# Softmax attention inside a larger kernel: values and gate logits from four column groups, turned back by VectorE

## The chip, the cores and the metric

The kernel runs on one core of one Trainium2 chip. The metric is the device time of one execution in microseconds (us). The stage that the change touches runs on all five engines of the core at once: TensorE (PE, with its weight loads shown as PEld), VectorE (DVE), ScalarE (ACT), GpSimd (POOL) and SyncE (SP, which here only issues DMAs).

## The reference

The reference is a chain of six blocks over 16 images of 128 channels and 32x32 pixels: two convolution blocks, softmax attention, a mixture of experts, a decaying linear attention, and a second mixture of experts. The change lies in the attention block and in the gate of the first mixture, which the kernel computes in the same stage. Cut to that:

```python
t = t + _L2_attn_ref(_ln_t(t), Wq, Wk, Wv, Wo)     # t: (16, 1024, 128), f32
t = t + _L2_ffn_ref(_ln_t(t), Wg, bg, ...)

q = (x @ Wq).reshape(b, s, 2, 4, 16)               # 8 heads of 16, in 2 groups
kk = (x @ Wk).reshape(b, s, 2, 16)
v = (x @ Wv).reshape(b, s, 2, 16)                  # Wv: (128, 32)
attn = softmax(einsum('bqkgd,btkd->bkgqt', q, kk) / sqrt(16))
out = einsum('bkgqt,btkd->bqkgd', attn, v).reshape(b, s, 128) @ Wo

logits = einsum('bsd,de->bse', x, Wg) + bg         # Wg: (128, 8)
topk_vals, topk_idx = top_k(logits, 2)
```

So every token of 128 numbers needs 32 numbers of value and, after attention, 8 logits.

## The kernel before, in words

`attention_stage` handles one image (1024 tokens) per pass. `body(n)` is written once for each engine; pass n does the attention of image n, prepares image n+1 (its normalised and transposed tokens, q, k, v, and the row maxima that softmax subtracts) and finishes image n-1 (output projection, second normalisation, gate logits, top 2, rank, and the scatter of the tokens to their experts). Passes run from -1 to 16; passes 3 to 12 are a loop of two passes each. A pass has 32 steps (`STEPS`), each one a quarter of the heads and queries against 128 keys.

In each step TensorE makes four score products (`scores`, L1268, into two alternating halves of `b_ps_s`), the four value products of the step before (`products`, L1278: 32 weight columns each, into the four column groups of `b_ps_o`), and two pairs of score products of which only the row maximum is wanted (`max_unit`, L1257, into two alternating halves of `b_ps_m`). ScalarE takes the exponential of the four scores (L1229). VectorE takes the two maxima (`reduce_unit`, L1018, line L1020). From step 12 on the maxima are those of the next image, so TensorE first waits there for `stacked`, the count of the loads that bring the split q and k parts back from DRAM (L820, L825); these loads start once GpSimd has made the third part of the last k half (`part_three`, L887).

Everything else on TensorE goes, one use at a time, through a single PSUM accumulator `b_ps_x` of 128x512. Which use comes at the end of which step is written out by hand:

```python
FINISH_FILLS = {"wo0": 7, "wo1": 8, "x20": 15, "x21": 16, "logits": 17, "rank": 22}
PREPARE_FILLS = {"xt0": 0, "xt1": 1, "q0": 2, "q1": 3, "k0": 4, "k1": 5, "v": 6, "mt0": MAX_FROM + MAX_HALF}
```

`use_x` (L1291) issues the products of a use on TensorE after `fill` has waited until the use before was read (`x_free`), and then raises `x_ready`. In the step that follows, the reader takes it out: ScalarE through its `read_out` (L1181) between its second and third exponential, or VectorE through its own (L1116) between its two maxima. Projections of q and k are read by both.

The values (`v`, step 6) are eight products on TensorE, one for each 128 tokens: the transposed tokens are the weights (128x128, f32) and `wv` with its 32 columns is streamed (L1317). Token t of a tile so stands on a partition, as `products` wants it. ScalarE copies them into `vs` (L1202), where the second 16 of each 32 columns stay at 1. TensorE needs them at the start of the next pass (`v_done`).

The logits (step 17) are made in the same way with 8 columns of `wg` (L1330). VectorE reads them in `gate` (L1050): it adds the bias (L1055), finds the eight largest of each token (L1062) and their places (L1067). Step 17 on VectorE also scales an output quarter (`scale_out`, L1029: L1034, L1036, L1040).

On GpSimd a pass is: ten scatters of the image before last (L938), each held back to its step, with the four `part_three` between them; `scales` (L857) for the second normalisation, after VectorE's statistics of step 11; the split of the maxima (L906); `normalise` (L869); the rank; and so on. At the stage's start GpSimd clears tiles (from L838) and SP loads the weights (from L786).

Of the kernel before, what the change touches and what calls it, by code (L numbers as in the profile page):

```python
# [13 lines left out]
P = 128  # L14
# [8 lines left out]
E = 8  # L23
# [580 lines left out]
def attention_stage(nc, T, route, slots_in, ident, dram):  # L604
# [3 lines left out]
    with ExitStack() as ctx:  # L608
# [4 lines left out]
        wo = sb("b_wo", [P, KV, C])  # L613
        wg = sb("b_wg", [P, E])
        bg = sb("b_bg", [P, E])
# [52 lines left out]
        loaded = sem("b_loaded")  # L668
        wo_loaded = sem("b_wo_loaded")
        const = sem("b_const")  # L670
        passed = sem("b_passed")
# [113 lines left out]
        def _(sp):  # L785
            sp.dma_start(wq[:], dram["L2_attn_Wq"]).then_inc(loaded, 16)  # L786
            sp.dma_start(wk[:], dram["L2_attn_Wk"]).then_inc(loaded, 16)
            sp.dma_start(wv[:], dram["L2_attn_Wv"]).then_inc(loaded, 16)
            sp.dma_start(wg[:], dram["L2_ffn_Wg"]).then_inc(loaded, 16)
            sp.dma_start(bg[:], dram["L2_ffn_bg"].rearrange("(a e) -> a e", a=1)  # L790
# [46 lines left out]
        def _(pool):  # L837
            pool.memset(wo[:], 0.0).then_inc(wo_zero, 1)  # L838
            pool.memset(mhalf[:], -0.5).then_inc(const, 1)
            pool.memset(eps[:], EPS_T).then_inc(const, 1)  # L840
# [46 lines left out]
            def part_three(dst, rows, m, k, half):  # L887

                n = 4 * m + 2 * k + half
                cols = slice(half * HALF, half * HALF + HALF)  # L890
                wait_apart(pool, part2_done, n + 1, passed)
                nc.gpsimd.tensor_tensor(dst[:, 2, cols], rest[0:rows, half, :], dst[:, 1, cols],
                                        ALU.subtract).then_inc(part3_done, 1)

            def count_earlier(m):
# [46 lines left out]
            def body(n, parity):  # L942
# [14 lines left out]
                for s in range(2 * TILES - SOON):  # L957
                    if earlier_one:
                        paced(n - 2, SOON + s, s)
                    if prepare and s and s <= len(parts):  # L960
                        dst, rows, k, half = parts[s - 1]
                        part_three(dst, rows, n + 1, k, half)
                if finish:
                    scales(n - 1, 1)
# [25 lines left out]
        def _(dve):  # L990
# [51 lines left out]
            def add_out(n, half):  # L1042
# [5 lines left out]
                dve.sem_inc(x_free, 1)  # L1048

            def gate(n):  # L1050

                m = n - 1
                g0 = 7 * m
                dve.wait_ge(x_ready, use(n, "logits") + 1)
                nc.vector.tensor_tensor(  # L1055
                    logits[:], ps_x[:, 0:TILES * E].rearrange("p (t e) -> p t e", e=E),
                    bg[:].rearrange("p (a e) -> p a e", a=1).broadcast_to([P, TILES, E]),
# [58 lines left out]
            def read_out(n, name):  # L1116
                m = n + 1
                if name[:2] == "wo":
                    add_out(n, int(name[2]))
                elif name[0] == "q":  # L1120
                    left_over(q_parts, P, m, 0, int(name[1]), n, name, DK ** -0.5)
                elif name[0] == "k":
                    left_over(k_parts, KV * DK, m, 1, int(name[1]), n, name, 1.0)
                elif name == "logits":
                    gate(n)
                elif name == "mt1":
                    minus_maxima(n, n, 1)
                elif name == "mt0":
                    minus_maxima(n, m, 0)
# [39 lines left out]
        def _(act):  # L1169
# [10 lines left out]

            def read_out(n, name, other):  # L1181
                m = n + 1
# [15 lines left out]
                elif name[0] == "k":  # L1198
                    part_one(k_parts, KV * DK, m, 1, int(name[1]), n, name, 1.0)
                elif name == "v":  # L1200
                    act.wait_ge(x_ready, use(n, "v") + 1)
                    nc.scalar.activation(  # L1202
                        vs[:, other, :, :, 0:DK],
                        ps_x[:, 0:TILES * KV * DK].rearrange("p (t k d) -> p t k d", k=KV, d=DK),
                        ACT.Copy).then_inc(v_done, 1)
                    act.wait_ge(v_done, m + 1)
                    act.sem_inc(x_free, 1)

            def body(n, parity):
                finish, prepare, steps = parts_of(n)  # L1210
                m = n + 1
                def others(s):

                    for name in filled_at(n, s - 1):
                        read_out(n, name, 1 - parity)
                    if s == FINISH_FILLS["logits"] + 2 and finish:
# [19 lines left out]
        def _(pe):  # L1236
# [41 lines left out]
            def products(n, s, parity):  # L1278
# [10 lines left out]
                last.then_inc(pv_done, 1)  # L1289

            def use_x(n, name):  # L1291

# [20 lines left out]
                elif name == "v":  # L1313
                    fill(n, "v")
                    w = KV * DK
                    for j in range(TILES):
                        last = nc.tensor.matmul(ps_x[:, j * w:(j + 1) * w], xT[0][:, j * P:(j + 1) * P],  # L1317
                                                wv[:], start=True, stop=True)
                    last.then_inc(x_ready, 1)
                elif name == "rank":  # L1320
# [6 lines left out]
                elif name == "logits":  # L1327
                    fill(n, "logits")
                    for j in range(TILES):
                        last = nc.tensor.matmul(ps_x[:, j * E:(j + 1) * E], xT[1][:, j * P:(j + 1) * P],  # L1330
                                                wg[:], start=True, stop=True)
                    last.then_inc(x_ready, 1)
                else:
# [1860 lines left out]
```

## Time and profile before

| | |
|---|---|
| median of three runs | 4169.49 us (4164.7 to 4171.19) |
| the profiled execution's own time | 4171.62 us |
| its span in the trace | 4169.9 us |
| PE busy | 3329.7 us, 80% of the span |
| DVE busy | 2956.5 us, 71% |
| ACT busy | 2088.2 us, 50% |
| POOL busy | 1711.9 us, 41% |

The attention stage lies between about 180 and 2180 us of the span. In the rows below, times are us from the span's start, durations us unless marked ns. "x16" behind a row counts the instructions merged into it; an f32 product is two weight-load and two matmul instructions. A matmul's modelled end lies after the moment at which the next instruction may start, so how long a product holds TensorE is read from the start of what follows. In brackets stands the idle time of that engine just before the row, and what ended it. "PEld" rows are weight loads. Pass numbers in the text are those of `body(n)`.

### The profile page before, as it was taken

The numbers are of one execution on the slowest core, as the hardware profiler recorded it, in microseconds if no ns is written. First come the engines' busy times: TensorE is split into PE (matmuls) and PEld (weight loads), VectorE is DVE, ScalarE is ACT, GpSimd is POOL, SyncE is SP. The second block draws the span as 40 slices with busy tenths as digits, with TensorE's granted clock in tenths as the row PEclk, the third lists the DMA queues.
The fourth block names the chain that finished last, engine by engine and source line by source line (L and its number), as shares of the span: only waits on it lengthen the run. The fifth ranks groups of instructions, "written<-read, shape, count | busy, mean of one in ns | idle before, by whom it ended". The sixth has DMA issues, their size and how long they took to land. (4 is left out here: it accounts for less than half of the span.)

```text
span 4169.9 us, 69037 instructions
## 1 busy us (share of the span) xinstructions
PE 3329.7 (80%) x20395; PEld 1660.4 (40%) x20397; DVE 2956.5 (71%) x6280; ACT 2088.2 (50%) x3690; POOL 1711.9 (41%) x2093
## 2 busy tenths in 40 slices
PE   2579999999999999999938997278877778548883
PEld 0212333333333333333216885155555555435552
DVE  7578888888888888888626664667776667546564
ACT  3326666666666666666726775012211222147671
POOL 2111233233323333333244555236666666337772
PEclk9769999999999999999968998599999999879995
DMA  2021121122220111111013332001111111033336
GB/s 91 22 36 24 28 40 39 39 40 40 41 40 23 29 37 38 38 40 40 12 40 113 105 104 83 10 21 37 39 38 40 37 36 37 25 114 102 98 99 256
DMA packets 122360, 226.28 MB, mean 54 GB/s; under 512 B 36048, under 2 KB 41416, under 8 KB 121880
## 3 DMA queue, kind: packets, MB, share of 16 engines
q1 hardware_dynamic: 82776, 142.33, 13.5%
q0 software_dynamic: 33664, 69.27, 5.2%
q10 hardware_dynamic: 5536, 9.99, 0.6%
q8 instruction: 188, 3.08, 0.3%
q14 instruction: 196, 1.61, 0.1%
HBM read 116.99 MB, written 104.50 MB: 53 GB/s over the span
## 5 line engine op out<-in xcount | busy, mean ns | idle before, releaser
L1229 ACT ACTIVATE b_probs<-b_ps_s 128x512 f32<-128x512 f32 x2048 | 1183.5, 596 | 654.4 <-PE b_ps_s L1273 615.9
L1020 DVE TENSOR_REDUCE b_maxes<-b_ps_m 128x1 f32<-128x1024 f32 x1024 | 1216.4, 1215 | 262.3 <-PE b_ps_m L1261 253.4
L1273 PE MATMUL b_ps_s<-b_qs,b_ks 99*128 99x512 bf16 x2048 | 785.0, 386 | 43.5 <-ACT b_probs L1229 13.6
L1261 PE MATMUL b_ps_m<-b_ks,b_qs 96*128 96x512 bf16 x2048 | 634.8, 392 | 66.5 <-DVE b_maxes L1020 46.9
L1285 PE MATMUL b_ps_o<-b_probs,b_vs 128*32 128x512 f32 x4096 | 545.5, 604 | 23.6 <-ACT b_probs L1229 22.8
L1273 PEld LDWEIGHTS b_ps_s<-b_qs,b_ks 99*128 99x128 bf16 x2048 | 197.9, 97 | 830.0 <-ACT b_probs L1229 683.8
L938 POOL DMA_INDIRECT slots_in<-b_xn,b_slot x256 | 250.9, 980 | 384.0 <-ACT b_probs L1229 336.5
L1905 POOL DMA_INDIRECT pair_rows<-e_y_out,e_xin x284 | 290.9, 1024 | 131.1 <-issue 83.5
L2543 POOL DMA_INDIRECT cards_in<-d_cards,d_slot x256 | 252.8, 988 | 182.2 <-DVE d_slot L2821 95.5
L2475 POOL DMA_INDIRECT d_y<-slots_out,d_slot_now x256 | 246.2, 962 | 136.8 <-issue 63.8
L1261 PEld LDWEIGHTS b_ps_m<-b_ks,b_qs 96*128 96x128 bf16 x2048 | 189.3, 99 | 242.0 <-DVE b_maxes L1020 117.5
L2943 ACT ACTIVATE d_o_chan<-d_ps_o 128x512 f32<-128x512 f32 x64 | 38.2, 597 | 412.0 <-PE d_ps_o L3080 412.0
L2706 DVE TENSOR_TENSOR d_inner<-d_ps_s,d_decay 128x512 f32<-128x512 f32 x256 | 169.0, 681 | 28.1 <-PE d_ps_s L3046 28.1
L1592 DVE SCALAR_TENSOR_TENSOR c_act<-c_ps_h,c_bias,c_half_way 128x512 f32<-128x512 f32 x142 | 106.4, 750 | 102.3 <-ACT c_half_way L1673 99.7
L1976 DVE TENSOR_TENSOR e_act_lo<-e_act,e_act_hi 128x512 fp32r<-128x512 f32 (+1 forms) x142 | 97.3, 685 | 108.0 <-ACT e_act_hi L2042 108.0
L1285 PEld LDWEIGHTS b_ps_o<-b_probs,b_vs 128*32 128x32 f32 x4096 | 80.9, 108 | 197.1 <-issue 144.8
L2739 DVE TENSOR_TENSOR d_state<-d_ps_k,d_block_mask 128x128 f32<-128x128 f32 x224 | 64.2, 287 | 107.9 <-PE d_ps_k L3072 107.8
L3064 PE MATMUL d_ps_o<-d_q_state,d_state 128*128 128x128 f32 x448 | 100.6, 307 | 50.2 <-DVE d_state L2739 44.3
L3071 PE MATMUL d_ps_k<-d_state,d_turn 128*128 128x128 f32 x384 | 83.2, 300 | 70.2 <-DVE d_v_tok L2732 69.9
L900 POOL TENSOR_TENSOR b_taken<-b_hit 128x64 bf16<-128x64 f32 x16 | 5.2, 324 | 326.5 <-DVE b_hit L1081 326.5
L861 POOL TENSOR_TENSOR b_rstd<-b_mv,b_eps 128x8 f32<-128x8 f32 x32 | 6.3, 198 | 311.1 <-DVE b_mv L1001 311.1
L3035 PE MATMUL d_ps_k<-d_wkv,d_xT 128*128 128x384 f32 x256 | 119.0, 548 | 13.8 <-DVE d_state L2739 11.9
(493 smaller groups left out, 6441.9 us busy)
## 6 DMA issues: line engine op xcount, KB each, us to landing
b_qs<-b_q_parts SPq DMA_DIRECT2D x96, 256.0 KB, 8.1
e_xin<-cards_in SPq DMA_DIRECT2D x71, 260.0 KB, 2.8
c_xin<-slots_in SPq DMA_DIRECT2D x71, 256.0 KB, 2.6
slots_out<-c_y_out SPq DMA_DIRECT2D x71, 256.0 KB, 2.0
f_pairs<-pair_rows SPq DMA_DIRECT2D x32, 512.0 KB, 7.9
b_q_parts<-b_qparts SPq DMA_DIRECT2D x16, 768.0 KB, 3.4
a_x<-in_x_dram SPq DMA_DIRECT2D x8, 1024.0 KB, 11.0
out_dram<-f_turned ACTq DMA_DIRECT2D x16, 512.0 KB, 6.8
```

What stands on the lines that cost most here:

```text
L938: nc.gpsimd.indirect_dma_start(out=slots_in, out_offset=bass.IndirectOffsetOnAxis(ap=slot[:, i:i + 1], axis=0), in_=xn[1][:, j * P:(j + 1) ...
L1020: nc.vector.tensor_reduce(maxes[:, kv, u:u + 1], ps_m[:, u % 2], AX.X, ALU.max).then_inc(m_free, 1)
L1229: nc.scalar.activation(probs[:, s % PROBS, j * HALF:(j + 1) * HALF], ps_s[:, j % 2], ACT.Exp).then_inc(exp_done, 1)
L1261: last = nc.tensor.matmul(ps_m[:, u % 2, half * HALF:(half + 1) * HALF], qs[0:STACK, buffer, h * PX + qt * P:h * PX + qt * P + P], ks[0:ST ...
L1273: nc.tensor.matmul(ps_s[:, j % 2], ks[0:rows, parity, kv * PX + tt * P:kv * PX + tt * P + P], qs[0:rows, parity, h * PX + half * HALF:h * ...
L1285: last = nc.tensor.matmul(ps_o[32 * j:32 * j + 32, :], vs[:, parity, tt, g // 2, :], probs[:, s % PROBS, j * HALF:(j + 1) * HALF], start=( ...
L1592: nc.vector.scalar_tensor_tensor(act_buf[0:rows, u], ps_h[0:rows, u, 1], bias[0:rows, j % RING_B, 2 + u:3 + u], half_way[0:rows, u], ALU.a ...
L1905: nc.gpsimd.indirect_dma_start(out=pair_rows, out_offset=bass.IndirectOffsetOnAxis(ap=pair_at[:, j % RING_X, t, PAIR:PAIR + 1], axis=0), i ...
L2475: nc.gpsimd.indirect_dma_start(out=y[:, i // TILES, i % TILES], out_offset=None, in_=slots_out, in_offset=bass.IndirectOffsetOnAxis(ap=slo ...
L2543: nc.gpsimd.indirect_dma_start(out=cards_in, out_offset=bass.IndirectOffsetOnAxis(ap=slot[:, buffer, i:i + 1], axis=0), in_=cards[:, buffe ...
L2706: tt(inner[:, c].rearrange("p (j l) -> p j l", j=GH), ps_s[:, :, c * P:(c + 1) * P], decay[:, g * GH:(g + 1) * GH], ALU.mult).then_inc(inn ...
L3035: mm(ps_k[:, 0:MIX_COLS], xT[0][:, t:t + P], wkv[:], start=True, stop=False)
```

## The change

Values and logits swap the two operands: the weights of 32 columns are loaded as weights, and the tokens are streamed, 256 columns in each of four products. Product j streams the tokens whose place in their tile of 128 lies between 32j and 32j+31 (a stride through `xT`), and writes to partitions 32j to 32j+31 of the accumulator, which is column group j. The result lies with channels on partitions, so VectorE turns every 32x32 block back (`nc.vector.transpose`, 128x256, PSUM to SBUF). For the logits `wg` is widened from 8 to 32 columns that GpSimd clears first; SP waits for that before it loads the 8. The values are now read out by VectorE instead of ScalarE, into `v_flip`, and a GpSimd copy lays them into `vs`; it stands in GpSimd's queue after the ten scatters and before `scales`. The logits' transpose stands at the head of `gate`, and the bias is added from `flip` in SBUF.

```diff
-        wg = sb("b_wg", [P, E])
+        wg = sb("b_wg", [P, 2 * DK])
+        flip = sb("b_flip", [P, TILES, 2 * DK])
+        v_flip = sb("b_vflip", [P, TILES, 2 * DK])
...
-            sp.dma_start(wg[:], dram["L2_ffn_Wg"]).then_inc(loaded, 16)
+            sp.wait_ge(wg_zero, 1)
+            sp.dma_start(wg[:, 0:E], dram["L2_ffn_Wg"]).then_inc(loaded, 16)
...
             pool.memset(wo[:], 0.0).then_inc(wo_zero, 1)
+            pool.memset(wg[:], 0.0).then_inc(wg_zero, 1)
...
+            def lay_values(m, other):
+
+                wait_apart(pool, v_flipped, m + 1, passed)
+                nc.gpsimd.tensor_copy(vs[:, other, :, :, 0:DK], v_flip[:].rearrange("p t (k d) -> p t k d", d=DK)
+                                      ).then_inc(v_done, 1)
...
+                if prepare:
+                    lay_values(n + 1, 1 - parity)
                 if finish:
                     scales(n - 1, 1)
...
+            def flip_values(n, m):
+
+                dve.wait_ge(x_ready, use(n, "v") + 1)
+                positive(dve, v_done, m)
+                nc.vector.transpose(v_flip[:].rearrange("p t r -> p (t r)"), ps_x[:, 0:TILES * 2 * DK]
+                                    ).then_inc(v_flipped, 1)
+                dve.wait_ge(v_flipped, m + 1)
+                dve.sem_inc(x_free, 1)
...
                 dve.wait_ge(x_ready, use(n, "logits") + 1)
+                nc.vector.transpose(flip[:].rearrange("p t r -> p (t r)"), ps_x[:, 0:TILES * 2 * DK]
+                                    ).then_inc(logits_flipped, 1)
+                dve.wait_ge(logits_flipped, n)
                 nc.vector.tensor_tensor(
-                    logits[:], ps_x[:, 0:TILES * E].rearrange("p (t e) -> p t e", e=E),
+                    logits[:], flip[:, :, 0:E],
...
-                elif name == "v":
-                    act.wait_ge(x_ready, use(n, "v") + 1)
-                    nc.scalar.activation(
-                        vs[:, other, :, :, 0:DK],
-                        ps_x[:, 0:TILES * KV * DK].rearrange("p (t k d) -> p t k d", k=KV, d=DK),
-                        ACT.Copy).then_inc(v_done, 1)
-                    act.wait_ge(v_done, m + 1)
-                    act.sem_inc(x_free, 1)
...
+            def by_quarters(n, w, k, name):
+
+                fill(n, name)
+                tokens = xT[k][:].rearrange("p (t j a) -> p t j a", j=4, a=2 * DK)
+                for j in range(4):
+                    last = nc.tensor.matmul(ps_x[32 * j:32 * j + 32, 0:TILES * 2 * DK], w[:], tokens[:, :, j],
+                                            start=True, stop=True, skip_group_check=True)
+                last.then_inc(x_ready, 1)
...
-                    for j in range(TILES):
-                        last = nc.tensor.matmul(ps_x[:, j * w:(j + 1) * w], xT[0][:, j * P:(j + 1) * P],
-                                                wv[:], start=True, stop=True)
-                    last.then_inc(x_ready, 1)
+                    by_quarters(n, wv, 0, name)
...
-                    for j in range(TILES):
-                        last = nc.tensor.matmul(ps_x[:, j * E:(j + 1) * E], xT[1][:, j * P:(j + 1) * P],
-                                                wg[:], start=True, stop=True)
-                    last.then_inc(x_ready, 1)
+                    by_quarters(n, wg, 1, name)
```

## Rows read from the trace of the kernel before

**Rows 1.** Busy time (instructions) of PE, PEld, DVE, ACT, POOL; PE clock; DMA.
```profile
620.00:735.00 115.00, 109.25 (x609) 36.78 (x606) 98.09 (x162) 78.54 (x139) 37.80 (x54) 1.00 0.19 37
```

**Rows 2.** Timeline around the values of pass 3: start, length, engine, line, operation.
```profile
643.01 1.06 PE L1285 MATMUL b_ps_o<-b_probs,b_vs 128*32 128x512 f32 x8
...
644.00 0.10 PEld L1273 LDWEIGHTS b_ps_s<-b_qs,b_ks 99*128 99x128 bf16 x1 [0.84 <-ACT b_probs L1229]
...
645.00 1.97 PE L1317 MATMUL b_ps_x<-b_wv,b_xT 128*128 128x32 f32 x16
...
645.38 1.21 DVE L1020 TENSOR_REDUCE b_maxes<-b_ps_m 128x1 f32<-128x1024 f32 x1
...
646.70 0.18 PEld L1273 LDWEIGHTS b_ps_s<-b_qs,b_ks 99*128 99x128 bf16 x1
...
647.66 1.22 DVE L1020 TENSOR_REDUCE b_maxes<-b_ps_m 128x1 f32<-128x1024 f32 x1 [1.07 <-PE b_ps_m L1261]
...
649.43 1.97 PEld L1301 LDWEIGHTS b_ps_x<-b_wo,b_onorm 128*128 128x128 f32 x16
```

**Rows 3.** Timeline around the logits of pass 3.
```profile
685.61 1.23 DVE L1020 TENSOR_REDUCE b_maxes<-b_ps_m 128x1 f32<-128x1024 f32 x1 [0.77 <-PE b_ps_m L1261]
685.63 1.85 PE L1330 MATMUL b_ps_x<-b_wg,b_xT 128*128 128x8 f32 x16
...
689.50 0.21 DVE L1055 TENSOR_TENSOR b_logits<-b_ps_x,b_bg 128x64 f32<-128x64 f32 x1
...
691.95 4.62 DVE L1020 TENSOR_REDUCE b_maxes<-b_ps_m 128x1 f32<-128x1024 f32 x4
...
693.23 0.60 PE L1261 MATMUL b_ps_m<-b_ks,b_qs 96*128 96x512 bf16 x2 [0.50 <-DVE b_maxes L1020]
```

**Rows 4.** Waits, 300 to 2000 us; step 12 in passes 2, 3, 14; last k load's issue, landing.
```profile
PE b_ps_s L1273 <- DMA b_ks<-b_k_parts: 3.7, 6, 1.6
...
551.53 0.39 PE L1273 MATMUL b_ps_s<-b_qs,b_ks 99*128 99x512 bf16 x1 [0.50 <-DMA b_ks<-b_k_parts]
...
554.16 0.10 PEld L1337 LDWEIGHTS b_ps_x<-ident,b_maxes 128*32 128x32 f32 x1
...
L825 SPq DMA_DIRECT2D b_ks<-b_k_parts x1: 423/423/423, 654.1 to 654.1; - x1
...
DMA to landing us min/median/max: 11.6/11.6/11.6
...
668.49 0.10 PEld L1337 LDWEIGHTS b_ps_x<-ident,b_maxes 128*32 128x32 f32 x1
...
669.84 0.61 PE L1261 MATMUL b_ps_m<-b_ks,b_qs 96*128 96x512 bf16 x2 [0.54 <-DVE b_maxes L1020]
...
L825 SPq DMA_DIRECT2D b_ks<-b_k_parts x1: 414/414/414, 1937.6 to 1937.6; - x1
...
DMA to landing us min/median/max: 10.6/10.6/10.6
...
1951.85 0.10 PEld L1337 LDWEIGHTS b_ps_x<-ident,b_maxes 128*32 128x32 f32 x1
```

**Rows 5.** Groups by line, 300 to 2000 us (busy, mean ns), and one link on VectorE.
```profile
L1027 DVE STREAM_TRANSPOSE b_oflip<-b_ps_o 128x512 f32<-128x512 f32 x59 | 41.8, 708 | 10.9 <-PE b_ps_o L1285 10.9
...
L1108 DVE TENSOR_SCALAR b_mparts<-b_ps_x 32x128 bf16<-32x128 f32 x29 | 7.8, 269 | 0.0
...
641.10 0.41 DVE L1015 CAST b_kparts<-b_rest 32x512 bf16<-32x512 f32 x1 [0.15 <-DVE b_rest L1009]
```

**Rows 6.** Timeline of GpSimd: first instruction of the scales in pass 3; the stage's first clearing.
```profile
668.93 0.20 POOL L861 TENSOR_TENSOR b_rstd<-b_mv,b_eps 128x8 f32<-128x8 f32 x1 [10.04 <-DVE b_mv L1001]
...
177.57 0.31 POOL L838 MEMSET b_wo<- 128x256 f32 x1 [31.27 <-POOLq L56]
```

**Rows 7.** Timeline: logits of pass 15 and of the finishing pass; a projection in pass -1.
```profile
2076.35 0.22 DVE L1055 TENSOR_TENSOR b_logits<-b_ps_x,b_bg 128x64 f32<-128x64 f32 x1 [2.61 <-PE b_ps_x L1330]
...
2141.79 3.58 PE L1330 MATMUL b_ps_x<-b_wg,b_xT 128*128 128x8 f32 x16 [0.69 <-ACT b_xT L1173]
...
202.67 1.92 PE L1254 MATMUL b_ps_x<-b_xT,b_wk 128*32 128x512 f32 x2 [1.47 <-DVEq L1014]
```

More of the change, by code:

```diff
@@ L669, in attention_stage @@
         wo_loaded = sem("b_wo_loaded")
+        wg_zero = sem("b_wg_zero")
+        v_flipped = sem("b_v_flipped")
+        logits_flipped = sem("b_logits_flipped")
         const = sem("b_const")
@@ L1123, in read_out @@
                     left_over(k_parts, KV * DK, m, 1, int(name[1]), n, name, 1.0)
+                elif name == "v":
+                    flip_values(n, m)
                 elif name == "logits":
@@ L1179, in part_one, with read_out @@
                                      scale=scale).then_inc(part1_done, 1)
-            def read_out(n, name, other):
+            def read_out(n, name):
                 m = n + 1
@@ L1214, in others @@
                     for name in filled_at(n, s - 1):
-                        read_out(n, name, 1 - parity)
+                        read_out(n, name)
                     if s == FINISH_FILLS["logits"] + 2 and finish:
@@ L1313, in use_x @@
                 elif name == "v":
-                    fill(n, "v")
-                    w = KV * DK
-                    for j in range(TILES):
-                        last = nc.tensor.matmul(ps_x[:, j * w:(j + 1) * w], xT[0][:, j * P:(j + 1) * P],
-                                                wv[:], start=True, stop=True)
-                    last.then_inc(x_ready, 1)
+                    by_quarters(n, wv, 0, name)
                 elif name == "rank":
@@ L1327, in use_x @@
                 elif name == "logits":
-                    fill(n, "logits")
-                    for j in range(TILES):
-                        last = nc.tensor.matmul(ps_x[:, j * E:(j + 1) * E], xT[1][:, j * P:(j + 1) * P],
-                                                wg[:], start=True, stop=True)
-                    last.then_inc(x_ready, 1)
+                    by_quarters(n, wg, 1, name)
                 else:
```

## The prediction

> **What bounds the kernel now.** I read the stretch table first, because the change lies only in the attention stage. In one pass of its image loop TensorE is busy 109.25 of 115 us at full clock (1.00 of 2.4 GHz), VectorE 98.09, ScalarE 78.54 [rows 1]. A share does not say which of the two ends a given wait, so I then read the timeline of one pass (pass 3) around each of the two places that change.
>
> At the values (step 6) TensorE sets the pace: its eight products begin at 645.00 and the next score's weights load at 646.70, so they hold the engine 1.70 us; VectorE then sits idle 1.07 us waiting for TensorE [rows 2]. At the logits (step 17) it is different. They hold TensorE as long, from 685.63, but VectorE works with no idle time over 0.15 us from 685.61 to 696.57: a maximum, the scaling of an output quarter, the first maximum of step 18, the logits at 689.50, top-8 and index search, then four maxima from 691.95. TensorE, back long before, waits 0.50 us for VectorE at 693.23 [rows 3]. So the reader should see two chains: TensorE's through step 6, VectorE's through steps 17 to 20.
>
> Last I read what stands between step 6 and the end of the pass. Step 12 needs the reloaded q and k parts. Their transfers start from the k projections, ahead of the values, so a faster product for the values does not move them. TensorE waits for them in six passes, in pass 2 for 0.50 us; the transposition at the end of step 12 starts 2.63 us after that wait ends [rows 4]. That offset gives step 12's start in the passes that do not wait.
>
> **The change part by part.**
>
> TensorE at the values. Out go eight f32 products (16 weight loads of 128 columns, 16 matmuls) that hold it 1.70 us. In come four products of 32 weight columns and 256 tokens into four column groups. The nearest row is the attention product: four column groups, the same 32 weight columns, 512 columns each, from 643.01 to the next score at 644.00, so 1.00 us for all four [rows 2]. Half the columns give 0.50 if everything streams and 1.00 if all is fixed; I take 0.55, near the first, since 512 columns dominate that row. TensorE gains 1.15 us (0.70 to 1.20). The bracket already holds both changes between full and column-group use of the array.
>
> On that point the Trainium skill (TensorEngine Tiling (Array Packing), Key Properties) says that changing the tiling mode drains the engine; no run here isolates that drain, and the attention product's row includes whatever it costs.
>
> ScalarE at the values. One copy of 128x256 leaves (an attention step gives ScalarE four of 128x512). ScalarE's 78.54 us of a pass [rows 1] leave it waiting for TensorE around this place, so I cost it at nothing; if that cover were gone the copy's absence would be a gain.
>
> VectorE at the values. In comes a 32x32-block transpose of 128x256 from PSUM plus a wait for itself before it frees the accumulator. A 128x512 transpose takes 708 ns and a 32x128 PSUM read 269 [rows 5]; between them 256 columns come to about 0.44 (0.27 to 0.71). A dependent instruction starts 0.15 after its predecessor's end, as the cast after the remainder does [rows 5]. Together 0.59 us. It falls in VectorE's 1.07 us of idle time and the idle time before its next maximum. The next user of the accumulator, the output projection at 649.43 [rows 2], would now be reached at 648.28. VectorE's earlier maximum, begun at 645.38, ends at 646.59 whatever happens [rows 2], then a maximum of 1.22 and the transpose bring 648.2, and the release reaches TensorE about 0.1 later: just in time. So 1.15 us are gained up to step 11.
>
> What is left of it at step 12. For every pass I took the last k load's issue plus landing time and compared it with step 12's start. Pass 3: 654.1+11.6 = 665.7 against 668.49-2.63 = 665.86, slack about 0.05 after some 0.1 of signalling. Pass 14, the last of fifteen: 1937.6+10.6 = 1948.2 against 1949.22, slack 0.95 [rows 4]. Behind that wait, at step 13, TensorE waits for VectorE, 0.54 us in pass 3 [rows 4] (0.17 to 0.56 in eleven others); that wait also shrinks, because VectorE's statistics of step 11 moved forward with the gain. A pass therefore keeps the smaller of 1.15 and slack plus VectorE wait. Passes 0 to 2 wait for the load and not for VectorE: 0. Passes 3, 5, 6, 7, 8, 11 and 13 keep 0.59, 0.39, 0.58, 0.17, 0.68, 0.35 and 0.68; passes 4, 9, 10, 12 and 14 keep the whole 1.15. The sum is 9.2 us out of the 17.3 that fifteen passes gain on TensorE. With 0.7 instead of 1.15 it is 6.9, with 1.2 it is 9.4.
>
> GpSimd. The copy into the value tile now lies in its queue behind the tenth scatter of the pass and ahead of the scales, whose first instruction sat idle 10.04 us for VectorE [rows 6]. A copy of some 0.4 us is hidden there, and TensorE needs the values only at the next pass. If the cover were gone, the normalised rows that step 15 transposes would come 0.4 late.
>
> Logits, passes 1 to 14. TensorE's 1.15 us are gained in front of VectorE's chain, where they only lengthen TensorE's wait: nothing. VectorE's chain gets the transpose and its own wait, 0.59 us (0.42 to 0.86), between 689.50 and the logits' addition, with the maxima of steps 18 to 20 queued behind, and TensorE waits for these. Nothing later in the pass waits for something begun before the logits, so each pass ends 0.59 later: 14 x 0.59 = +8.3 us (+5.9 to +12.0).
>
> Pass 15 and the finishing pass. Here no maxima are left. In pass 15 VectorE idles 2.61 us until the logits are there [rows 7], so TensorE's whole 1.15 counts: -1.15. In the finishing pass nothing lies beside the logits and TensorE goes at half pace: 3.58 us [rows 7] where pass 3 has 1.85 [rows 3]. A 512-column projection at the same half pace takes 1.92 [rows 7]; half of it is about 1.0. So 3.6 becomes 1.0+0.6: -2.0.
>
> Start. One more GpSimd clearing and SP's wait for it: the clearing sits early in GpSimd's queue, SP's loads of the gate weights, bias and output weights stand behind the wait. The clearing of eight times as much takes 0.31 [rows 6]; I charge 0.1. Pass -1's values lie beside 16 us of waiting for loads: nothing.
>
> **Sum.** -9.2 + 8.3 - 1.15 - 2.0 + 0.1 = -4.0 us against the profiled execution's 4171.62 (span 4169.9 and 1.7 around it): 4167.6. That execution stood 2.1 above the median of 4169.49, so in terms of the median 4165.5. With the terms' bounds it runs from about 4162 to 4173.
>
> **Rivals.**
> - The whole gain of TensorE arrives, as its 95% busy share suggests: 29 uses x 1.15 plus 2.0, some -35 us, 4134. Against it stand the 0.50 us that TensorE waits for VectorE behind the logits [rows 3] and the landing times [rows 4]. The Trainium skill (TensorEngine Tiling (Array Packing), When to Use Tiling) recommends just this, swapping the streamed and the stationary operand and using four column tiles where the streamed one is at most 32 wide; the same page (PSUM Bottleneck) warns that draining PSUM is not sped up. The trace bears out the warning at the logits.
> - The gain at the values is kept in every pass, because the loads land earlier in relation to step 12: a landing took 11.6 us in pass 3 and 10.6 in pass 14 [rows 4] with nothing in the program different. Then -17.3+8.3-3.1 = -12, 4157. Against it, TensorE already idles until the landing in six passes, 3.7 us in all [rows 4].
> - Slower: the four products do not run beside each other, since here all four read one tile at a stride. Four at about 0.5 are 2.0 us against 1.70. Place: step 6 and 17; it decides as soon as the four hold TensorE longer than 1.70. Then the values cost 0.3 in about eight passes that have no load wait to absorb it (+2.4), the logits' transposes still +8.3, the last two passes +1.3: +12, 4181. Against it, the attention products, with four different streams, overlap. In this case the change does not do what it says.
>
> **How the numbers follow.** My forecast gets 0.62, the first rival 0.08, the second 0.15, the slower one 0.15. A measurement of this kernel can tell about 0.2%, 8.3 us, from no change, so "same" is 4161 to 4178. Faster: 0.08+0.15 and a tenth of my own case, 0.29. Slower: most of the third rival and a little of mine, 0.15. Same: 0.56. The range takes in the second rival with some width and nearly reaches the third: 4150 to 4178; my own case alone is 4162 to 4173.
>
> **What would show it.** Right: four products of 256 columns in 0.5 to 0.6 us; a transpose near 0.44 us; in most passes longer TensorE waits for the k loads at step 12; TensorE's wait for VectorE after the logits grown from 0.50 to about 2.2 us; step 20 about 0.6 later after the logits than before. Wrong: VectorE idle ahead of the logits' transpose, k loads that land earlier, or products that hold TensorE over 1 us.

## The result and the profile after

The kernel after takes 4192.21 us (median of 20 runs, 4173.02 to 4202.98), the kernel before, run beside it, 4170.99 (20 runs, 4162.15 to 4175.76): a ratio of 1.005 with a 95% interval of 1.004 to 1.0059, so slower by about 21 us. The forecast was 4165.5 in a range of 4150 to 4178. A trace shows one execution, faster or slower than the median: 4179.43 us (span 4177.6) for the kernel after, and among the experiments 4173.4 for the values alone, 4185.83 for both products repeated and 4191.41 for the whole change with the tiles last, so that rows show less or more of a loss than the medians do.

The new work came at about the forecast size. The timeline of the kernel after around the values of pass 3, answering to [rows 2]:

```profile
647.32 0.64 PE L1317 MATMUL b_ps_x<-b_xT,b_wv 128*32 128x256 f32 x8
647.89 0.10 PEld L1294 LDWEIGHTS b_ps_s<-b_qs,b_ks 99*128 99x128 bf16 x1 [0.41 <-issue]
...
649.97 0.43 DVE L1069 STREAM_TRANSPOSE b_vflip<-b_ps_x 128x256 f32<-128x256 f32 x1
...
650.52 0.38 PE L1294 MATMUL b_ps_s<-b_qs,b_ks 99*128 99x512 bf16 x1
650.52 1.97 PEld L1331 LDWEIGHTS b_ps_x<-b_wo,b_onorm 128*128 128x128 f32 x16
```

The four products hold TensorE from 647.32 to 647.89, 0.57 us. The transposition ends at 650.40, and the first weight load of the output projection starts at 650.52, in the same hundredth as the last score ahead of it: just in time. Groups by line, 300 to 2000 us (busy, mean ns), answering to [rows 5]:

```profile
L1069 DVE STREAM_TRANSPOSE b_vflip<-b_ps_x 128x256 f32<-128x256 f32 x15 | 6.4, 427 | 0.0
L905 POOL COPY b_vs<-b_vflip 128x256 f32<-128x256 f32 x15 | 6.1, 409 | 2.9 <-DVE b_vflip L1069 2.9
L1079 DVE STREAM_TRANSPOSE b_flip<-b_ps_x 128x256 f32<-128x256 f32 x14 | 6.0, 429 | 0.0
```

What came on top of it stands behind the logits. The same kernel's timeline in pass 3, answering to [rows 3]:

```profile
686.82 0.64 PE L1317 MATMUL b_ps_x<-b_xT,b_wg 128*32 128x256 f32 x8
...
690.60 0.43 DVE L1079 STREAM_TRANSPOSE b_flip<-b_ps_x 128x256 f32<-128x256 f32 x1
...
691.06 0.22 DVE L1082 TENSOR_TENSOR b_logits<-b_flip,b_bg 128x64 f32<-128x64 f32 x1
...
691.49 1.06 PE L1306 MATMUL b_ps_o<-b_probs,b_vs 128*32 128x512 f32 x8
...
693.52 4.62 DVE L1035 TENSOR_REDUCE b_maxes<-b_ps_m 128x1 f32<-128x1024 f32 x4
694.80 0.11 PEld L1282 LDWEIGHTS b_ps_m<-b_ks,b_qs 96*128 96x128 bf16 x2 [2.22 <-DVE b_maxes L1035]
694.80 0.61 PE L1282 MATMUL b_ps_m<-b_ks,b_qs 96*128 96x512 bf16 x2 [1.93 <-DVE b_maxes L1035]
...
697.07 1.94 PE L1306 MATMUL b_ps_o<-b_probs,b_vs 128*32 128x512 f32 x8
```

TensorE's wait for VectorE grew from 0.50 to 1.93 us, near the 2.2 of the forecast. But look at the attention product before and after that wait, the same eight instructions: 1.06 us, then 1.94. The stretch table shows the clock beside them. Columns are those of [rows 1]: busy time of PE, PEld, DVE, ACT, POOL, then the granted clock. First the kernel after, pass 3:

```profile
688.00:692.00 4.00, 3.96 (x26) 0.93 (x24) 3.75 (x14) 3.10 (x6) 0.00 (x0) 1.00 0.00 2
692.00:696.00 4.00, 1.98 (x14) 0.48 (x7) 3.93 (x23) 1.33 (x4) 0.00 (x0) 1.00 0.00 0
696.00:700.00 4.00, 4.00 (x15) 0.73 (x15) 2.14 (x2) 1.77 (x4) 0.00 (x0) 0.57 0.00 0
700.00:704.00 4.00, 3.96 (x21) 1.13 (x19) 3.73 (x9) 3.06 (x7) 1.68 (x8) 1.00 0.00 0
```

Then the kernel before, the same place of its pass 3 (its logits start 1.2 us earlier):

```profile
686.80:690.80 4.00, 3.96 (x25) 1.57 (x25) 3.74 (x18) 2.22 (x4) 0.00 (x0) 1.00 0.00 0
690.80:694.80 4.00, 3.41 (x18) 0.83 (x17) 3.96 (x19) 2.65 (x7) 0.00 (x0) 1.00 0.01 2
694.80:698.80 4.00, 3.96 (x26) 1.03 (x25) 3.44 (x8) 3.18 (x6) 0.19 (x1) 1.00 0.01 2
```

In the kernel before TensorE was idle for 0.59 of the four microseconds around its wait, and the clock stayed at 1.00 of 2.4 GHz. In the kernel after it was idle for 2.02, and in the next four the granted clock was 0.57 in the mean, so for most of them the lower level, 1.2 GHz. VectorE, which had the chain until then, is idle for almost half of that stretch (busy 2.14): the end of it is now set by a TensorE at half pace. This happens behind the logits of passes 1, 2, 3, 6, 8, 9, 12 and 13: from the start of the logits to the transposition of step 28 those passes take 39.3 to 39.6 us, the other six 37.9, and every pass before took 37.5.

The same thing happens at step 12. Pass 10 of the kernel after, timeline of TensorE:

```profile
1489.99 1.06 PE L1306 MATMUL b_ps_o<-b_probs,b_vs 128*32 128x512 f32 x8
...
1494.11 0.39 PE L1294 MATMUL b_ps_s<-b_qs,b_ks 99*128 99x512 bf16 x1 [2.08 <-DMA b_ks<-b_k_parts]
...
1495.14 1.93 PE L1306 MATMUL b_ps_o<-b_probs,b_vs 128*32 128x512 f32 x8
```

The shorter values bring TensorE earlier to a load that lands no earlier. The wait is longer, and after it the product takes 1.93 us. In this execution that happened in passes 4, 10 and 14, behind waits of 1.57, 2.08 and 2.07; it did not happen in pass 0, where the wait was 2.73 and the product behind it took 1.06. The waits of TensorE, 300 to 2000 us (in all, times, longest), answering to the first row of [rows 4]:

```profile
PE b_ps_m L1282 <- DVE b_maxes L1035: 54.4, 61, 1.9
...
PE b_ps_s L1294 <- DMA b_ks<-b_k_parts: 16.9, 13, 2.7
```

The loads' wait grew from 3.7 to 16.9 us. That is TensorE time which the shorter values free and which then lies idle, and it is not harmless.

### The profile page after: what moved, and what is told of

Read it like the earlier page. It is cut to its first block and busy times, and to the rows that moved or that the text cites. A ratio compares the mean times of both kernels' runs of the same rounds, so it can differ in the third digit from the quotient of the medians.

```text
span 4177.6 us, 68591 instructions
## 1 busy us (share of the span) xinstructions
PE 3301.5 (79%) x20141; PEld 1602.9 (38%) x20141; DVE 2971.6 (71%) x6312; ACT 2087.0 (50%) x3674; POOL 1717.0 (41%) x2110
## 5 line engine op out<-in xcount | busy, mean ns | idle before, releaser
L1294 PE MATMUL b_ps_s<-b_qs,b_ks 99*128 99x512 bf16 x2048 | 790.2, 389 | 57.4 <-DMA b_ks<-b_k_parts 16.9
L1306 PE MATMUL b_ps_o<-b_probs,b_vs 128*32 128x512 f32 x4096 | 554.0, 613 | 23.6 <-ACT b_probs L1250 22.8
```

The source lines that it names most:

```text
L1294: nc.tensor.matmul(ps_s[:, j % 2], ks[0:rows, parity, kv * PX + tt * P:kv * PX + tt * P + P], qs[0:rows, parity, h * PX + half * HALF:h * ...
L1306: last = nc.tensor.matmul(ps_o[32 * j:32 * j + 32, :], vs[:, parity, tt, g // 2, :], probs[:, s % PROBS, j * HALF:(j + 1) * HALF], start=( ...
```

## The experiments

Theory "clock": TensorE's longer waits let its clock fall, so that the change costs more than the work it adds. Rival "chain": the added work on VectorE and GpSimd, and what waits for it, is all there is. Each kernel below was timed against the kernel before, in 6 to 12 runs; its ratio stands with its 95% interval. Where products are repeated, the same result is written again.

### Each half of the change alone

Values changed, logits as before; then logits changed, values as before:

```diff
-                    by_quarters(n, wg, 1, name)
+                    for j in range(TILES):
+                        last = nc.tensor.matmul(ps_x[:, j * E:(j + 1) * E], xT[1][:, j * P:(j + 1) * P],
+                                                wg[:, 0:E], start=True, stop=True)
```

> Only the values are changed; the logits are made as before. Clock theory (the changed kernel loses because TensorE, being done sooner, waits longer, and its clock then falls to 1.2 GHz for some us): no fall of the clock behind the logits in any pass, some behind the wait for the k loads at step 12 (2 to 5 passes, about 2 us each), so 4162 to 4178. Chain theory (only the longer work of VectorE costs): the values cost VectorE nothing on the path, so the gain of 5 to 9 us is seen, 4160 to 4166.

Measured: 4187.82 (4173.4 to 4203.05), ratio 1.0049 [1.003, 1.0068]. Both expectations missed: the half that was to gain cost as much as the whole change. Its trace has no fall of the clock behind the logits, and four at step 12 (passes 0, 7, 9, 10), where the way from the values to the transposition of step 12 takes 25.5 to 26.8 us instead of 22.8 to 24.1. In this trace the attention stage is no longer than in that of the kernel before, so the loss in the median is not read from it, but from the kernels below that differ from this one by repeated products alone.

> Only the logits are changed; the values are made as before. Clock theory: 14 passes x 0.4 us of VectorE's chain, less 3 us in the last two passes, and 8 to 14 falls of the clock at about 1.45 us each: 4183 to 4194. Chain theory: 14 x 0.4 less 3, so 4171 to 4176, and the clock as in the kernel before.

Measured: 4201.31 (4197.4 to 4207.09), ratio 1.008 [1.0064, 1.0095]. Beyond even the clock's side. Eleven of its passes take 39.2 to 40.8 us behind the logits, the other three 37.9; a further fall stands at step 12 of pass 0.

### More TensorE work in place of the wait

The logits' four products made four times in passes with maxima behind them, all else as in the change; then VectorE's transposition alone, put idle into the kernel before ahead of the logits' addition:

```diff
-                for j in range(4):
+                for j in list(range(4)) * times:
```

> The changed kernel, but TensorE makes the four products of the logits four times over in passes 1 to 14 (same result, about 2.1 us of work in place of 0.57). Clock theory: TensorE's wait for VectorE shrinks from 1.93 to about 0.4 us, the clock stays at 2.4 GHz behind the logits, and the time falls by 10 to 20 us against the changed kernel: 4172 to 4182, more work on TensorE being faster. Chain theory: VectorE's chain is as long as in the changed kernel, so the time is the same or longer: 4190 or more.

Measured: 4183.19, ratio 1.0031 [1.0021, 1.0041]. 1.3 us more of TensorE work in each of 14 passes makes the change 9 us *faster*. The waits for the maxima fall from 54.4 us to 37.9, below the 38.8 of the kernel before, no fall of the clock is left behind the logits, and every pass takes 38.0 there. The time is 1 us above the clock's range; the falls at step 12 are still there.

> The kernel before with one idle 128x256 transpose (and the wait for it) put ahead of the logits' addition on VectorE; TensorE as before. Clock theory: VectorE's chain grows by 0.58 us in 14 passes and in the last two, TensorE's wait grows only from 0.5 to 1.1 us, and the clock falls seldom or never: 4175 to 4183. Chain theory: this alone carries nearly the whole loss of the changed kernel, 4186 to 4194.

Measured: 4174.33, ratio 1.0014 [1.0004, 1.0023]; 0.7 below the clock's range and 12 below the chain's; 38.0 us behind the logits in every pass instead of 37.5, TensorE's wait there at most 0.98, no falls beyond those of the kernel before. So the transposition itself costs 0.4 to 0.5 us a pass, some 4 to 6 us in all.

The same at the values: their products made three times, and then that together with the logits' four times:

> The values alone are changed, but TensorE makes their four products three times over (same result, about 1.7 us as in the kernel before), so it reaches the wait for the k loads no sooner than before. Clock theory: the waits at step 12 are as short as before, the clock does not fall there, and the time is that of the kernel before within 4 us: 4165 to 4173. Rival (the reading by VectorE, the copy on GpSimd or later loads cost it): as the values alone, 4184 to 4192.

Measured: 4174.32, ratio 1.0009 [0.9999, 1.002]. 13 us below the values alone, with more work. 1.3 above the clock's range, far from the rival's. Three times over, the products hold TensorE 1.43 us, not quite the 1.70 of the kernel before; its trace has no falls beyond those of that kernel.

> The changed kernel with the values' products three times and those of the logits four times over, so TensorE is held about as long as before at both places. Clock theory: no falls of the clock beyond those of the kernel before, VectorE's longer chain costs 14 x 0.5 us, the last two passes give back some 2 us: 4172 to 4178, with a narrow spread. Rival: 4183 to 4195, as the changed kernel or the one with the logits repeated.

Measured: 4176.24, ratio 1.0016 [1.0005, 1.0028], on the clock's side in time. The clock's other sign missed: its trace has two falls at step 12 that the kernel before lacks, in passes 0 and 7, behind load waits of 2.90 and 1.66. The whole change with TensorE kept busier costs 6 us, about what the transposition of the logits alone does, though the last two passes should give back 3 and the new tiles (below) cost something too.

### The work at the end of step 11 instead

Values alone, made once, so that the gain stays; products of 1.1 us are repeated at the end of step 11, ahead of the wait for the loads:

```diff
+                    if prepare and s == MAX_FROM and steps:
+                        hold(n)
```

> The values alone are changed, made once, and TensorE repeats their products twice (about 1.1 us, result thrown away) at the end of step 11, right ahead of the wait for the k loads. Clock theory: the idle time at that wait, not the place of the values, makes the clock fall, so the time is that of the kernel before or a few us less: 4162 to 4172. Rival: as the values alone, 4184 to 4192 or more, as TensorE has more to do.

Measured: 4173.64, ratio 1.0001 [0.9987, 1.0014]. 14 us below the values alone, but 1.6 above the clock's range. No falls beyond those of the kernel before.

### What the read-out and the tiles cost

Products of the values as before, read by VectorE and GpSimd as in the change (the values of each 32x32 block so end up in another order):

> TensorE's products of the values and all of the logits as in the kernel before; only the reading is that of the change: VectorE turns 32x32 blocks and GpSimd copies them, ScalarE has nothing to copy (the values so get into another order within their blocks). Clock theory: TensorE's waits are as before, 4166 to 4172. Rival: this carries the loss of the values alone, 4180 to 4192.

Measured: 4177.4, ratio 1.0022 [1.0011, 1.0032], between the two and 5 us above the clock's range. In its trace TensorE's step 7 starts within 0.02 us as before, so the read-out delays nothing there. But TensorE's waits are not as before: at step 12 it waits 3.08 us for the k loads in pass 0 (1.57 in the kernel before) and 1.92 in pass 3 (none before), and behind both the clock falls, though its products are the old ones. This opened a second question, and three kernels took what was left apart: the new tiles with both products and read-outs as before (GpSimd clears them once at the start, which the change does for the gate weights alone); that with an idle GpSimd copy; that with an idle VectorE transposition in step 7.

```diff
-        wg = sb("b_wg", [P, E])
+        wg = sb("b_wg", [P, 2 * DK])
+        flip = sb("b_flip", [P, TILES, 2 * DK])
+        v_flip = sb("b_vflip", [P, TILES, 2 * DK])
```

> The kernel before, with the change's two new tiles, the widened gate weights and their clearing, but with both products and both read-outs as before. In the run that only moved the reading of the values to VectorE and GpSimd, TensorE's step 7 started to within 0.02 us as before, but the last k loads landed 0.5 us later and step 12 waited for them. If that comes from where the tiles now lie in memory, this kernel shows it too: 4175 to 4180, and last k loads landing near 11.6 us in the median of the passes. If it comes from the moved work, this is the kernel before: 4166 to 4173, loads at 11.2 or below.

Measured: 4174.53 against 4166.71, ratio 1.0017 [1.0008, 1.0026]. The tiles with their clearing cost about 7 us: the time came on the side of their place, though the last k loads did not land as that side expected. Over all six loads of passes 0 to 14 the median landing is 11.3 us against 11.1 before. Its trace has one fall that the kernel before lacks, at step 12 of pass 3, where that kernel does not wait at all:

```profile
671.15 0.39 PE L1283 MATMUL b_ps_s<-b_qs,b_ks 99*128 99x512 bf16 x1 [1.59 <-DMA b_ks<-b_k_parts]
...
672.12 1.70 PE L1295 MATMUL b_ps_o<-b_probs,b_vs 128*32 128x512 f32 x8
```

From the values to the transposition of step 12 this pass takes 26.7 us instead of 23.7, so in this execution the clock is part of the cost.

> As the kernel with the change's tiles alone, plus an idle GpSimd copy of 128x256 in each pass where the change has its copy of the values. If the GpSimd copy is what makes the k loads land later, 4175 to 4180 and at least 4 above the kernel with the tiles alone; if not, the same as that one to within 3.

Measured: 4172.77, ratio 1.0016 [1.0006, 1.0025], the same as the tiles alone. The GpSimd copy costs nothing, as predicted.

> As the kernel with the change's tiles alone, plus an idle 128x256 transposition on VectorE in step 7 of each pass (from SBUF), where the change turns the values. VectorE has 1.07 us of idle time there, so by the prediction's reading it costs nothing: the same as the kernel with the tiles alone to within 3. If VectorE's extra work there makes something late that the k loads hang on, 4175 to 4182 and at least 4 above it.

Measured: 4180.06, ratio 1.0034 [1.0022, 1.0046], 5.5 above the tiles alone, so a miss for the prediction's reading. In its trace the loop's odd passes take 0.28 us more behind the logits and 0.35 more from step 28 to the next values; the kernel with the real read-out shows neither. Its trace has the fall in pass 3 as well, behind a wait of 1.50. Why the idle one costs more is open.

The tiles declared last, a tile of the old size where the gate weights stood, so that every other tile lies where it lay before:

> The kernel with the change's tiles alone, but the two new tiles and the widened gate weights declared last (a tile of the old size stands where the gate weights stood), so that every other tile of the stage lies where it lay before; the added clearing and SP's wait stay. If the 7 us of the tiles-alone kernel come from where the other tiles lie, this is the kernel before to within 2.5; if from the clearing, the wait or anything that follows from the code's length, 6 to 8 above it.

Measured: 4172.43, ratio 1.0005 [0.9996, 1.0015]. Between the two, nearer to the place of the tiles by the ratio, but the interval overlaps that of the tiles alone. In its trace TensorE waits 1.09 us in pass 3 and no fall follows.

### A version that beats both

With the tiles last, two more: logits by quarters only in pass 15 and the finishing pass; and that with the values by quarters and the repeated products of 1.1 us ahead of step 12.

```diff
-                elif name == "logits":
+                elif name == "logits" and not parts_of(n)[1]:
+                    by_quarters(n, wg, 1, name)
+                elif name == "logits":
                     fill(n, "logits")
```

> As the kernel with the tiles declared last, and the logits by quarters only in pass 15 and the finishing pass, where no maxima stand behind them. The prediction's terms for these two, -1.15 and -2.0, give 3 us below the kernel with the tiles declared last. If the shorter products let the clock fall there too, the same as that one or above it.

Measured: 4169.38, ratio 1.0001 [0.9992, 1.001]: 3.05 us below the kernel with the tiles last, where 3 were expected, though the two intervals overlap.

> Tiles declared last, values by quarters with the products repeated ahead of step 12 to keep TensorE busy, logits by quarters only in the last two passes. By the clock reading and the place of the tiles together: 4173.6 less 7 less 3, so 4161 to 4167 and 3 to 8 below before. If the tiles' place is not the cause, 4169 to 4174.

Measured: 4157.6 (4154.4 to 4164.88, 10 runs) against 4168.39, ratio 0.9975 [0.9965, 0.9984]: faster than both kernels, 10.8 us below the kernel before and 3.4 below the range that was expected. Its TensorE at step 12 of pass 3:

```profile
664.64 1.07 PE L1329 MATMUL b_ps_x<-b_xT,b_wv 128*32 128x256 f32 x16
666.55 0.39 PE L1297 MATMUL b_ps_s<-b_qs,b_ks 99*128 99x512 bf16 x1 [0.85 <-DMA b_ks<-b_k_parts]
...
667.52 1.07 PE L1309 MATMUL b_ps_o<-b_probs,b_vs 128*32 128x512 f32 x8
```

The repeated products at 664.64 fill the first part of what would be idle time, the rest is a wait of 0.85, and the attention product behind it keeps its 1.07. Between the start and the last passes the granted clock falls only where the kernel before has it too, at the loop's returns.

The last pair takes this version apart: the whole change with the tiles last, and this version without the repeated products.

> The whole change, with its two new tiles and the gate weights declared last. The tiles' place alone was worth 2 to 5 us between the two kernels that differ in nothing else, so by that 4 to 9 us below the change, ratio 1.003 to 1.004, and still above before by the falls of the clock. If place was the larger part, 1.001 or below.

Measured: 4184.09, ratio 1.0032 [1.0021, 1.0043], as expected for the place of the tiles: 8.1 us below the change, though the two intervals just overlap.

> The fastest kernel (values by quarters, late logits, tiles last) without the repeated products ahead of step 12. If keeping TensorE busy there is what makes the values pay, this one falls back by 8 to 14 us, ratio 0.9995 to 1.001. If the tiles' place and the late logits made the gain, it stays at 0.9975 to within 0.001.

Measured: 4168.17, ratio 0.9991 [0.998, 1.0003]: it falls back by 10.6 us in the medians, which is the expected size, and by 6.7 in the ratios, which compare each kernel with the one before run beside it; the ratio is just below the range that was given. TensorE's waits for the k loads in this kernel, then in the one with the repeated products, 300 to 2000 us:

```profile
PE b_ps_s L1297 <- DMA b_ks<-b_k_parts: 21.3, 13, 3.6
```

```profile
PE b_ps_s L1297 <- DMA b_ks<-b_k_parts: 4.8, 6, 1.8
```

The trace without them has falls at step 12 in passes 0, 1, 3, 4 and 12, the one with them none there. The one in pass 3, as stretches:

```profile
668.00:672.00 4.00, 2.46 (x15) 0.47 (x12) 4.00 (x9) 1.79 (x3) 0.00 (x0) 1.00 1.05 171
672.00:676.00 4.00, 2.39 (x12) 0.59 (x12) 2.42 (x12) 1.19 (x2) 2.18 (x4) 0.83 0.01 3
676.00:680.00 4.00, 4.00 (x21) 1.13 (x17) 1.80 (x4) 2.27 (x4) 0.27 (x2) 0.75 0.00 0
```

The only edit between these two kernels is 1.1 us of needless products a pass, and the one that does them is faster.

## Why the prediction was wrong

**The step that failed** is the price of TensorE's idle time. At the logits the prediction says that TensorE's 1.15 us "only lengthen TensorE's wait: nothing". At the values it lets a pass keep what is left after the wait and charges nothing for the wait itself. In the trace the granted clock goes to the lower level behind the first of these waits in eight passes and behind the second in three, and each fall behind the logits costs 39.4 less 37.9, some 1.5 us. The rows of before gave no such fall within a pass: their longest wait at these places was 1.6 us, and the kernel's clock losses stood at the loop's returns. They did show the half pace in the finishing pass [rows 7]; the prediction used it there and did not ask what brings it on. Most of the signs it named for being right came (the products' and the transposition's length, the longer waits), but none of its signs looks at the clock.

The Trainium skill (TensorE: Matmul & The Clock Gate, What's actually happening) states that the lower rate is TensorE's default and that activity releases it. The trace agrees on the two levels, since the eight-instruction attention product takes 1.06 us at one and 1.94 at the other.

**What the pieces measured.** In the profiled execution of the kernel after, the attention stage, from the values of pass -1 to the logits of the finishing pass, is 11.3 us longer than before. Behind the logits, up to step 28, passes 1 to 14 take 17.5 us more: 14 transpositions at the 0.4 that the passes without a fall show (37.9 less 37.5) are 5.6, the eight falls the other 12. From the values to the logits they take 6.2 less; the rest lies at the loop's returns and in pass 15. Over all executions the mean granted clock goes the same way: 0.912 for the 20 of the kernel after, 0.913 for the eight of the values alone, 0.918 for the 25 of the kernel before that ran beside these.

From the whole change with the tiles last to the same with logits by quarters only in the last two passes the median drops by 15.9 us (4184.09 to 4168.17). The two traces lie 21.4 apart, and 17.6 of that stand behind the logits: 5.6 for 14 transpositions, 12 for seven falls, of which the one in pass 1 lasts longer. Keeping TensorE busy ahead of step 12 gives a further 10.6 by the medians, 6.7 by the ratios (0.9991 less 0.9975), whose intervals just overlap. Clear of their intervals are the values alone [1.003, 1.0068] against their products three times [0.9999, 1.002] or repeated ahead of step 12 [0.9987, 1.0014], and the whole change [1.004, 1.0059] against both repeated [1.0005, 1.0028]: more work on TensorE, less time. Declaring the tiles last gives 8.1 for the change and some 5 for the kernel with the tiles alone (by the ratios). The prediction had nothing in its sum for the tiles' place.

**Values, -9.2.** Near in the total, wrong pass by pass, so the nearness is partly luck. In the profiled execution passes 1 to 14 reach the logits, counted from the values, 6.2 us sooner in all. The eleven without a fall at step 12 gain 10.6 where 5.7 were forecast: passes 1 and 2, put at 0, gain 1.16 and 0.75, and pass 3 gains 1.13 for 0.59. Passes 4, 10 and 14, forecast at 1.15 each, lose 4.4 together, because the clock fell. A pass's slack, read from one execution, did not hold in the next: pass 1 waited 0.80 us for its loads in the kernel before and not at all in the kernel after. So for the passes without a fall the second rival, the gain kept in every pass, came nearer; the first, TensorE's whole gain at both places, is out.

With the clock held, the version that beats both gets 11.8 us from the values (4169.38 to 4157.6). That is not TensorE time saved, since the products and their repetition hold it about as long in a pass as before (0.57 and 1.07 against 1.70). In pass 6 TensorE's waits for VectorE ahead of step 12 and at step 13, 0.44 and 0.56 us in the kernel before, are gone: VectorE's work there came forward, as the prediction had it for step 13.

**Logits, +8.3.** Too large as work: 0.4 us a pass, not 0.59, so 5.6. The transposition measured 0.43 as forecast, but the addition behind it starts 0.03 after its end (691.06), not 0.15. The falls came on top.

**Pass 15 and the finishing pass, -1.15 and -2.0.** Supported for both together: 3.05 us, by medians whose intervals overlap. In the traces of the kernels before and after, the way from the logits of pass 15 to those of the finishing pass takes 64.7 us instead of 67.3, more than the 1.15 forecast, with a mean granted clock of 0.90 instead of 0.86; how much of it the clock is the runs do not tell. In the finishing pass the logits' addition starts 1.63 us behind the products' start instead of 3.62, so -2.0; the products took 1.08 us, for which the prediction had 1.0:

```profile
2153.35 1.08 PE L1317 MATMUL b_ps_x<-b_xT,b_wg 128*32 128x256 f32 x8 [0.69 <-ACT b_xT L1202]
2154.49 0.45 DVE L1079 STREAM_TRANSPOSE b_flip<-b_ps_x 128x256 f32<-128x256 f32 x1 [11.05 <-PE b_ps_x L1317]
```

**The products, the copy.** 0.57 us against 0.55, so the slower rival (products that do not overlap, over 1.70) is out; that the kernel was slower all the same has another mechanism. The GpSimd copy costs nothing.

**What stays open.** The wait behind the logits is 1.90 to 1.93 us in all 14 passes, yet the clock fell in 8 of them, and in 11 with the same waits in the kernel with the logits alone; the runs do not tell which pass it takes. The halves do not add up: against the kernel before, the values alone cost 19 us by the medians, the logits alone 32, both together 21. Why the place of the tiles costs 5 to 8 us is not settled, nor that it is their place: the intervals with and without the tiles declared last overlap, and the landing times differ by 0.2 us in the median. The fall in pass 3 is a lead from one execution of each kernel.

## What to carry to other kernels

Time saved on TensorE ahead of a wait need not be free when it only lengthens the wait: read the granted clock of the stretch behind, and compare the length of one product on both sides of the wait. Before shortening TensorE's work, ask what ends the next wait; if it is a load or another engine's chain, either leave the work or put other work in the gap, as the version that beat both kernels did. And run the new tiles with the old work once: here they and their clearing moved the time by about 7 us, more than the 4 that the change was forecast to gain.

## What the runs showed of the hardware

Four f32 products with 32 weight columns and 256 strided columns in four column groups held TensorE for 0.57 us. The 32x32-block transposition of 128x256 f32 took 427 to 429 ns on VectorE from PSUM, and 433 from SBUF. The GpSimd copy of 128x256 f32 took 409 ns. Not expected: after a wait of 1.93 us in which VectorE ended last, and after one of 2.08 for a load, the same attention product took 1.94 and 1.93 us instead of 1.06; after a wait of 0.85 it took 1.07, and after one of 2.73 in pass 0 of the kernel after 1.06, so the length of the wait alone does not tell. And two kernels that differ only in the place of their tiles differed by 8.1 us of 4190 in their medians, with intervals that just overlap (1.004 to 1.0059 and 1.0021 to 1.0043).
